# Expert stage of a four-part transformer kernel written out step by step

## Chip, cores and metric

The kernel runs on one core of a Trainium2 chip. The metric is the device time of one execution in microseconds (us); lower is better.

## The reference

`x` is one sequence of 2048 tokens by 128 channels, in f32. Four residual blocks follow one another, each on the layer norm of its input: a causal attention with 16 heads and rotary positions, a stack of two layers with local attention, an attention whose heads share one key and value, and a mixture of experts. Only the last is touched here:

```python
logits = xf @ router_w + router_b
top_w, sel = jax.lax.top_k(logits, TOP_K)            # TOP_K = 2, 8 experts
gates = jax.nn.softmax(top_w, axis=-1)
def body(i, acc):
    h = jax.nn.gelu(xf @ w1[i] + b1[i], approximate=False)   # 128 -> 512
    out_i = h @ w2[i] + b2[i]                                # 512 -> 128
    gate_i = jnp.sum(gates * (sel == i), axis=-1, keepdims=True)
    return acc + out_i * gate_i
out = jax.lax.fori_loop(0, NUM_EXPERTS, body, jnp.zeros_like(xf))
...
x = x + _L1_ffn_ref(_layernorm(x, axis=-1), ...)
```

## The kernel before

`build` (L1946) calls one function for each stage. A stage is a block with a program for each engine and hand-written semaphores; between stages all engines meet at a barrier. `x` stays in SBUF as 16 tiles of 128 tokens. The last two stages are a layer norm, `layernorm_stage` (L64, called as "ln3"), which leaves the normed input turned, `xnT` (128 channels by 2048 tokens), and `experts_stage` (L1671). A layer norm can be given a list of loads, which `load_ahead` (L54) issues on SyncE's queue (SP) and waits for at the block's end; "ln3" has none before.

The expert stage computes every expert for every token and weights the result with a gate that is zero for tokens that did not choose it. Its work falls into 32 steps, one for each expert and each of 4 groups of 512 tokens (`GROUPS`, `HB`). Values are held as a high and a low f16 half, and each product is the sum of three f16 products. Of one step:

- TensorE (PE), `hidden` (L1773): for each of 4 chunks of 128 hidden units three matmuls of 512 columns (L1780 to L1782) into PSUM bank c.
- ScalarE (ACT), L1833 and L1834: for each chunk the gelu is computed twice from the PSUM bank, once to f32 (`hf[c]`) and once to f16 (`hh`). The bank is free for the next step after the second.
- VectorE (DVE), `low` (L1882): `hf - hh`, the low half, in f16 (L1888).
- PE, `output` (L1784): 48 matmuls of 128 columns (L1792 to L1794) into bank 4 + g.
- DVE, `add` (L1890): four times `x += gate * y` (L1897).

PE runs `hidden` of the next step ahead of `output` of this one. The steps stand in a hardware loop over pairs of experts (`Fori`, four passes); at a pass's end there is no next `hidden` to put ahead, so the last `output` follows directly on the one before. GpSimd (POOL), `split` (L1926), scales the weights of an expert and makes their halves, six operations on 128x512; it may start on expert e when expert e - 2 is done, while DVE is in the steps. SP loads w1, w2 and b1 of an expert once ScalarE has finished the expert before it in the same buffers.

Ahead of the loop comes the router, one thing after the other: 9 loads (L1733 to L1742), 16 f32 matmuls for the logits (L1759), the choice of two experts and their gates on DVE with one exponential on ACT (L1841 to L1872), 16 transposes of the gates (L1765), their copies on ACT (L1819), 16 matmuls with the output biases b2 (L1770), and 4 additions of them to x (L1876). Only then do both loops start.

## Time and profile before

| | us |
|---|---|
| median of 3 runs (3238.86 to 3243.82) | 3243.6 |
| the profiled execution, its own time | 3241.41 |
| its span | 3239.7 |
| TensorE busy | 2844.2 (88%) |
| VectorE busy | 2311.4 (71%) |
| ScalarE busy | 1752.4 (54%) |
| GpSimd busy | 2070.9 (64%) |

The span runs from the first to the last instruction of the profiled execution; 1.7 us lie around it. Busy shares are averages over all stages. The layer norm ahead of the experts begins at 3008.8 us, the expert stage at 3022.0, its loop at 3049.7, and its last matmul ends at 3234.9; the rest, up to 3239.7, is the last addition and the store of `out`.

### The profile page before, as it was taken

How to read it: one execution, taken by the hardware profiler on the slowest of the kernel's cores; microseconds unless marked ns; L12 is line 12 of the kernel's file. 1: busy time of each engine (PE TensorE's matmuls, PEld its weight loads, DVE VectorE, ACT ScalarE, POOL GpSimd, SP SyncE). 2: the span in 40 equal slices, each digit the busy share in tenths (PEclk: the TensorE clock that was granted, in tenths of full speed). 3: DMA queues.
4: the chain of work that ended last, by engine and by line, in shares of the span. 5: the costliest groups of instructions: out<-in, count | busy, mean ns of one | idle time of the engine just before them, and what ended most of it. 6: DMA issues, size and time to landing. Idle time of an engine off the chain costs nothing. (4 is left out here: it accounts for less than half of the span.)

```text
span 3239.7 us, 51853 instructions
## 1 busy us (share of the span) xinstructions
PE 2844.2 (88%) x18128; PEld 1358.2 (42%) x18128; DVE 2311.4 (71%) x3159; ACT 1752.4 (54%) x3590; POOL 2070.9 (64%) x1562
## 2 busy tenths in 40 slices
PE   3899889889989577777768999999999999999698
PEld 2445445444544244445532333333333333333466
DVE  5776777677666277467557777777777777777587
ACT  3556656665665256446524555555555555555487
POOL 4788888888888455335424666666666666666332
PEclk8999999999999789889878999999999999999799
DMA  4000000000000211011000000000000000000000
GB/s 86 1 1 1 1 1 1 1 1 1 1 1 1 50 24 27 24 25 26 17 16 1 1 1 1 1 1 1 1 1 1 1 1 1 1 1 1 21 20 26
DMA packets 45811, 31.55 MB, mean 10 GB/s; under 512 B 24654, under 2 KB 38528, under 8 KB 45568
## 3 DMA queue, kind: packets, MB, share of 16 engines
q1 hardware_dynamic: 45568, 28.43, 3.8%
q8 instruction: 138, 2.26, 0.3%
q14 instruction: 105, 0.86, 0.1%
HBM read 17.94 MB, written 1.05 MB: 6 GB/s over the span
## 5 line engine op out<-in xcount | busy, mean ns | idle before, releaser
L1588 POOL TENSOR_TENSOR at_acc_pool<-at_acc_pool,at_pT 128x512 f32<-128x512 f32 x576 | 771.3, 1339 | 381.5 <-ACT at_pT L1461 362.2
L1461 ACT ACTIVATE at_pT<-ps 128x512 f32<-128x512 f32 x1024 | 556.2, 595 | 448.8 <-PE ps L1379 448.8
L627 POOL TENSOR_TENSOR at_acc<-at_acc,at_pT 128x512 f32<-128x512 f32 (+3 forms) x512 | 626.6, 1224 | 140.2 <-ACT at_pT L400 83.4
L1493 DVE TENSOR_REDUCE at_negm<-ps 128x1 f32<-128x2048 f32 x256 | 586.7, 2292 | 139.1 <-PE ps L1360 135.2
L1388 PE MATMUL ps<-at_pT,V 128*64 128x512 f32 x2048 | 495.9, 605 | 0.7 <-ACT at_pT L1461 0.7
L400 ACT ACTIVATE at_pT<-ps 128x512 f32<-128x512 f32 (+3 forms) x640 | 307.3, 533 | 244.5 <-PE ps L241 172.9
L499 DVE TENSOR_REDUCE at_negm<-ps 128x1 f32<-128x128 f32 (+15 forms) x256 | 325.4, 1281 | 102.7 <-PE ps L276 102.5
L1378 PE MATMUL ps<-at_q_hh,k_hl 128*128 128x512 f16 x1024 | 392.3, 383 | 0.6 <-ACT at_pT L1461 0.6
L1379 PE MATMUL ps<-at_q_ml,k_uh 128*128 128x512 f16 x1024 | 389.1, 380 | 0.0
L259 PE MATMUL ps<-at_pT,at_V 128*64 128x512 f32 (+3 forms) x1280 | 282.2, 544 | 0.6 <-ACT at_pT L400 0.6
L274 PE MATMUL ps<-at_k_hh,at_q_hl 128*128 128x512 f16 (+3 forms) x640 | 160.9, 350 | 83.2 <-DVE at_negm L499 82.0
L240 PE MATMUL ps<-at_q_hl,at_k_hh 128*128 128x512 f16 (+3 forms) x640 | 225.3, 352 | 7.6 <-ACT at_pT L400 7.5
L1388 PEld LDWEIGHTS ps<-at_pT,V 128*64 128x64 f32 x2048 | 124.2, 136 | 255.5 <-issue 254.3
L241 PE MATMUL ps<-at_q_hm,at_k_lm 128*128 128x512 f16 (+3 forms) x640 | 220.0, 349 | 0.0
L1378 PEld LDWEIGHTS ps<-at_q_hh,k_hl 128*128 128x128 f16 x1024 | 99.3, 97 | 273.8 <-issue 198.0
L1522 DVE TENSOR_TENSOR at_acc_dve<-at_acc_dve,at_pT 128x512 f32<-128x512 f32 x192 | 173.4, 903 | 6.0 <-ACT at_pT L1461 6.0
L1360 PE MATMUL ps<-k_hl,at_q_hh 64*128 64x512 f16 x512 | 156.6, 386 | 8.7 <-DVE at_negm L1493 7.2
L518 DVE TENSOR_REDUCE at_den<-ps 128x4 f32<-128x512 f32 x64 | 44.1, 690 | 158.8 <-PE ps L303 158.7
L1360 PE MATMUL ps<-k_uh,at_q_hh 64*128 64x512 f16 x512 | 156.6, 386 | 0.0
L1157 ACT ACTIVATE loc_probs<-ps,loc_negm 128x128 f32<-128x128 f32 x256 | 90.1, 378 | 93.3 <-DVE loc_negm L1264 93.3
L974 POOL TENSOR_TENSOR loc_sq<-loc_raw,loc_wtab 128x512 f32<-128x512 f32 x32 | 40.4, 1263 | 146.8 <-DVE loc_ss L1251 146.8
L1888 DVE TENSOR_TENSOR moe_hl<-moe_hf,moe_hh 128x512 f16<-128x512 f32 x128 | 108.8, 871 | 35.7 <-ACT moe_hh L1834 34.8
(251 smaller groups left out, 5757.2 us busy)
## 6 DMA issues: line engine op xcount, KB each, us to landing
loc_vs<-loc_v SPq DMA_DIRECT2D x64, 128.0 KB, 2.3
moe_w<-L_ffn_w SPq DMA_DIRECT2D x16, 256.0 KB, 3.0
loc_wqkv<-L_ffn_wqkv SPq DMA_DIRECT2D x3, 768.0 KB, 5.3
wo<-L_attn_wo SPq DMA_DIRECT2D x2, 512.0 KB, 9.2
wq<-L_attn_Wq SPq DMA_DIRECT2D x2, 512.0 KB, 5.5
WoD<-L_attn_Wo SPq DMA_DIRECT2D x2, 512.0 KB, 6.0
out<-x SPq DMA_DIRECT2D x4, 256.0 KB, 2.3
loc_h<-xf SPq DMA_DIRECT2D x8, 127.0 KB
```

Source lines behind the costliest of these rows:

```text
L240: nc.tensor.matmul(out, k_hh[h % 2][:, k], q_hl[h % 2][:, cols], start=True, stop=False)
L259: mm = nc.tensor.matmul(ps[a * HD:(a + 1) * HD, OB, cols], V[h % 3][:, kt, :], pT[s % RING][:, cols], start=(kt < 2), stop=(r == g and i > ...
L400: nc.scalar.activation(pT[s % RING][:, first * P:], ps[:, ST + s % 2, first * P:], ACT.Exp).then_inc(probs_ready, 1)
L499: nc.vector.tensor_reduce(negm[:, j:j + 1], banks[:, 0:(j + 1) * P], AX_X, ALU.max, negate=True).then_inc(m_taken, 1)
L627: pool.tensor_tensor(mine[:, cols], first[:, cols], pT[(s + kt) % RING][:, cols], ALU.add).then_inc(added, 1)
L1360: mm = nc.tensor.matmul(ps[:, MX + c, :], q_hh[u % 4][half, cols], k[half, keys], start=True, stop=True)
L1378: nc.tensor.matmul(out, k_hl[:, k], q_hh[u % 4][:], start=True, stop=False)
L1379: nc.tensor.matmul(out, k_uh[:, k], q_ml[u % 4][:], start=False, stop=True).then_inc(st_ready, 1)
L1388: mm = nc.tensor.matmul(ps[a * HD:(a + 1) * HD, OB, :], V[:, kt, :], pT[kt % RING][:], start=(kt < 2), stop=(kt >= NT - 2))
L1461: nc.scalar.activation(pT[kt % RING][:], ps[:, ST + kt % 2, :], ACT.Exp).then_inc(probs_ready, 1)
L1493: nc.vector.tensor_reduce(negm[u % 2][:, m:m + 1], ps[:, MX:MX + 4, :].rearrange("p b n -> p (b n)"), AX_X, ALU.max, negate=True).then_inc ...
L1588: pool.tensor_tensor(mine[:], first[:], pT[b][:], ALU.add).then_inc(added["pool"], 1)
```

## The change

The loops are gone: all 32 steps stand one after another, each engine's program without a branch, so `hidden(s + 1)` stands ahead of `output(s)` at every step but the last. The same arithmetic is done, apart from the f16 half of the hidden values, which is now rounded from the f32 gelu.

- The loads of the router, of the first two experts, of b2 and of b1 for all eight experts (15 loads, the eight of b1 with elements of 4 bytes) are given to the layer norm "ln3". The loads of experts 2 to 7 start when POOL has split what was in the buffer.
- POOL splits expert 0 first and then fills `iota`; the low half of x is made on DVE, which had been POOL's.
- PE does the logits and goes straight on to `hidden(0)`. DVE does its part of the router between the low halves of steps 0, 1 and 2; `add(0)` waits for the gates.
- ACT computes one gelu a chunk, to f32, and copies it to f16 afterwards; the bank is free after the gelu. The exponential stands after step 1, with a load of its table and one of the gelu's table around it.
- The gates are turned and the biases b2 multiplied and added in steps 3 to 6, one group of tokens in each. Group 3's transposes stand after `hidden(7)` and right ahead of its bias matmuls.

```diff
-def experts_stage(nc, stage, ps, x, xnT, const, ins, out):
+def experts_stage(nc, stage, ps, x, xnT, const, ins, pre, out):
+    STEPS = EXPERTS * GROUPS
+    HID_BANK, Y_BANK = 0, 4
+    BIAS_STEP = 3
...
+        def bias_group(s):
+            return s - BIAS_STEP if BIAS_STEP <= s < BIAS_STEP + GROUPS else None
+        def adds_with(s):
+            return s + 1 + max(0, min(s - BIAS_STEP + 1, GROUPS))
...
         @block.sync
+            for e in range(2, EXPERTS):
+                n = e % 2
+                sp.wait_ge(w_split, 2 * (e - 1))
+                sp.dma_start(w1[n][:], ins["L1_ffn_w1"][e]).then_inc(w_in[n], 16)
+                sp.dma_start(w2[n][:], ...).then_inc(w_in[n], 16)
...
         @block.tensor
+            def hidden(s):
+                if g == 0:
+                    pe.wait_ge(w_split, 2 * e + 1)
+                if e == 0:
+                    pe.wait_ge(x_split, g + 1)
+                for c in range(FCH):
+                    if s > 0:
+                        pe.wait_ge(h_out, FCH * (s - 1) + c + 1)
...
+            def output(s):
+                if g == 0:
+                    pe.wait_ge(w_split, 2 * e + 2)
+                if s == GROUPS - 1:
+                    pe.wait_ge(l_done, 1)
...
+                pe.wait_ge(h_low, FCH * s + FCH)
...
+            def turn_gates(g):
+                pe.wait_ge(gates_ready, 1)
+                pe.wait_ge(y_added, adds_with(g) if g < BIAS_STEP else adds_with(BIAS_STEP))
...
+            def biases(g):
+                pe.wait_ge(gT_out, g + 1)
...
-            with pe.Fori(0, EXPERTS // 2) as i:
-                pe.wait_ge(w_split, i * 4 + 2)
-                hidden(i, 0, 0)
-                for n in range(2):
-                    for g in range(GROUPS):
-                        if g + 1 < GROUPS:
-                            hidden(i, n, g + 1)
-                        elif n == 0:
-                            pe.wait_ge(w_split, i * 4 + 4)
-                            hidden(i, 1, 0)
-                        output(i, n, g)
+            mm.then_inc(l_ready, 1)
+            hidden(0)
+            for s in range(STEPS):
+                g = bias_group(s)
+                if g is not None and g < GROUPS - 1:
+                    turn_gates(g)
+                if s + 1 < STEPS:
+                    hidden(s + 1)
+                if g == GROUPS - 1:
+                    turn_gates(g)
+                if g is not None:
+                    biases(g)
+                output(s)
...
         @block.scalar
-                            nc.scalar.activation(hf[c][:], ps[:, c, :], ACT.Gelu, bias=b1[n][:, c:c + 1], scale=1 / W_UNIT)
-                            nc.scalar.activation(hh[g % 2][c][0][:], ps[:, c, :], ACT.Gelu, bias=b1[n][:, c:c + 1], scale=1 / W_UNIT)\
-                                .then_inc(h_out, 1)
+            def gelu(s, c):
+                act.wait_ge(h_ready, FCH * s + c + 1)
+                if s > 0:
+                    act.wait_ge(h_low, FCH * (s - 1) + c + 1)
+                nc.scalar.activation(hf[c][:], ps[:, HID_BANK + c, :], ACT.Gelu, ...).then_inc(h_out, 1)
+            def high(s, c):
+                act.wait_ge(h_out, FCH * s + c + 1)
+                if s > 1:
+                    act.wait_ge(y_ready, s - 1)
+                nc.scalar.activation(h_h[s % 2][c][:], hf[c][:], ACT.Copy).then_inc(h_hi, 1)
...
+            for s in range(STEPS):
+                if bias_group(s - 1) is not None:
+                    g = bias_group(s - 1)
+                    act.wait_ge(gT_turned, g + 1)
+                    nc.scalar.activation(gT[:, QG * g:QG * g + QG, :], ...).then_inc(gT_out, 1)
+                for c in range(FCH):
+                    gelu(s, c)
+                    if c > 0:
+                        high(s, c - 1)
+                high(s, FCH - 1)
+                if s == 1:
+                    act.wait_ge(gap_ready, 1)
+                    nc.scalar.activation(egap[:], gap[:], ACT.Exp).then_inc(egap_ready, 1)
...
         @block.vector
+            add(0)
+            for s in range(1, STEPS):
+                if s + 1 < STEPS:
+                    low(s + 1)
+                if bias_group(s) is not None:
+                    add_biases(bias_group(s))
+                add(s)
...
         @block.gpsimd
+            def split(e):
+                if e >= 2:
+                    pool.wait_ge(w_in[n], 32 * (e // 2))
+                    pool.wait_ge(y_ready, GROUPS * (e - 1))
...
+            split(0)
+            for e in range(EXPERTS):
+                pool.memset(iota[:, e:e + 1], float(e)).then_inc(iota_ready, 1)
+            pool.wait_ge(iota_ready, EXPERTS)
+            for e in range(1, EXPERTS):
+                split(e)
...
 def build(nc, ins, out):
-                layernorm_stage(nc, ps, x, xn, xnT, ident, "ln3")
+                loads3 += [(pre["b1"][:, e, :], ins["L1_ffn_b1"][e].rearrange("(k p) -> p k", p=P)) for e in range(EXPERTS)]
+                layernorm_stage(nc, ps, x, xn, xnT, ident, "ln3", loads=loads3)
```

The first place where the order matters is PE at the start of the expert stage. Before (`moe_gates` are the gates, `moe_gT` the turned gates, `moe_b` with them b2):

```order
L1759 MATMUL ps<-moe_rw,xnT 128x8 x16
L1765 MATMUL ps<-ident,moe_gates 8x128 x16
L1770 MATMUL ps<-moe_b,moe_gT 128x128 x16
L1798 UNCONDITIONAL_BRANCH
L1798 ISA
L1777 ISA
L1780 MATMUL ps<-moe_x_h,moe_w_h 128x512
```

and now:

```order
L1793 MATMUL ps<-moe_rw,xnT 128x8 x16
L1751 MATMUL ps<-moe_x_h,moe_w_h 128x512
L1752 MATMUL ps<-moe_x_l,moe_w_h 128x512
L1753 MATMUL ps<-moe_x_h,moe_w_l 128x512
L1751 MATMUL ps<-moe_x_h,moe_w_h 128x512
```

The transposes and the bias matmuls, 32 instructions that need the gates, no longer stand between the logits and the first hidden matmul.

The second is DVE, which has the router's work. Before, in one piece, with the four additions of the biases behind it:

```order
L1841 TENSOR_TENSOR moe_logits<-ps,moe_rb 128x128
L1845 MAX moe_top<-moe_logits 128x8 x16
L1848 MAX_INDEX moe_topi<-moe_top,moe_logits 128x8 x16
L1850 CAST moe_topf<-moe_topi 128x32
L1852 TENSOR_TENSOR moe_gap<-moe_top 128x16
L1855 TENSOR_SCALAR moe_esum<-moe_egap 128x16
L1857 RECIPROCAL moe_g<-moe_esum 128x16
L1859 TENSOR_TENSOR moe_g<-moe_g,moe_egap 128x16
L1863 TENSOR_TENSOR moe_hot<-moe_topf,moe_iota 128x128 x2
L1868 TENSOR_TENSOR moe_hot<-moe_hot,moe_g 128x128 x2
L1870 TENSOR_TENSOR moe_gates<-moe_hot 128x128
L1872 TENSOR_SCALAR moe_gates_u<-moe_gates 128x128
```

and now, from the last low half of step 1 (`moe_hl_3`) to the first of step 2; the logits, the maxima, the indices and the gap stand ahead of this piece, on either side of step 0's low halves:

```order
L1849 TENSOR_TENSOR moe_hl_3<-moe_hf,moe_hh_3 128x512
L1894 TENSOR_TENSOR moe_hot<-moe_topf,moe_iota 128x128 x2
L1897 TENSOR_SCALAR moe_esum<-moe_egap 128x16
L1899 RECIPROCAL moe_g<-moe_esum 128x16
L1901 TENSOR_TENSOR moe_g<-moe_g,moe_egap 128x16
L1905 TENSOR_TENSOR moe_hot<-moe_hot,moe_g 128x128 x2
L1907 TENSOR_TENSOR moe_gates<-moe_hot 128x128
L1909 TENSOR_SCALAR moe_gates_u<-moe_gates 128x128
L1861 SCALAR_TENSOR_TENSOR x<-ps,moe_gates_u,x 128x128 x4
L1849 TENSOR_TENSOR moe_hl_0<-moe_hf,moe_hh_0 128x512
```

The low halves of step 2 are now behind the second half of the gates and behind `add(0)`, and with them `output(2)` on PE.

The third is ACT around the exponential, now:

```order
L1823 ACTIVATE moe_hh_3<-moe_hf 128x512
L1841 ACT_TABLE_LOAD
L1841 ACTIVATE moe_egap<-moe_gap 128x16
L1815 ACT_TABLE_LOAD
L1815 ACTIVATE moe_hf<-ps,moe_b 128x512 x2
L1823 ACTIVATE moe_hh_0<-moe_hf 128x512
```

Before, the exponential stood ahead of the loop, with no table load of its own. Now it stands between the last copy of step 1 and the first gelu of step 2. No table load stands between a gelu and a copy.

## Rows read from the trace of the kernel before

**Rows 1.** Windows over the stage: busy time by engine, PE clock, DMA share.
```profile
core 0: us, PE busy (x) PEld busy (x) DVE busy (x) ACT busy (x) POOL busy (x), PEclk, DMA share, GB/s
3022.00:3049.70 27.70, 14.57 (x80) 12.73 (x80) 11.52 (x63) 5.12 (x13) 17.83 (x25) 0.56 0.16 40
3076.10:3234.90 158.80, 148.02 (x1672) 105.64 (x1669) 124.65 (x221) 131.81 (x220) 49.36 (x36) 1.00 0.08 22
```

**Rows 2.** Chain of work that ended last, ahead of the loop: start, length, what.
```profile
3022.87 2.46 DMA moe_b<-L_ffn_b
3025.37 7.01 PE ps L1759 x32
3033.90 2.19 DVE moe_topi L1848 x16
3037.29 0.86 DVE moe_esum L1855
3042.13 3.54 PE ps L1765 x16
3045.67 4.14 PE ps L1770 x32
```

**Rows 3.** Timeline, PE: start, length, matmul, wait in brackets; first matmuls of sections.
```profile
3049.73 0.61 PE L1780 MATMUL ps<-moe_x_h,moe_w_h 128*128 128x512 f16 x1
3052.26 0.42 PE L1780 MATMUL ps<-moe_x_h,moe_w_h 128*128 128x512 f16 x1
...
3073.45 0.22 PE L1792 MATMUL ps<-moe_w_h,moe_hh 128*128 128x128 f16 x1
3076.13 0.38 PE L1780 MATMUL ps<-moe_x_h,moe_w_h 128*128 128x512 f16 x1
3078.72 0.22 PE L1792 MATMUL ps<-moe_w_h,moe_hh 128*128 128x128 f16 x1
...
3084.34 0.22 PE L1792 MATMUL ps<-moe_w_h,moe_hh 128*128 128x128 f16 x1 [0.19 <-DVE moe_hl L1888]
3093.38 0.23 PE L1792 MATMUL ps<-moe_w_h,moe_hh 128*128 128x128 f16 x1 [0.93 <-DVE moe_hl L1888]
```

**Rows 4.** Timeline, ACT: casts, table load, both gelus of one chunk.
```profile
3022.02 2.19 ACT L1814 ACTIVATE moe_x_h<-xnT 128x512 f16<-128x512 f32 x4 [1.27 <-PEq L51]
...
3050.74 1.28 ACT L1833 ACT_TABLE_LOAD   x1 [4.07 <-DVE moe_hot L1880]
3052.03 0.69 ACT L1833 ACTIVATE moe_hf<-ps,moe_b 128x512 f32<-128x512 f32 x1
3052.62 0.68 ACT L1834 ACTIVATE moe_hh<-ps,moe_b 128x512 f16<-128x512 f32 x1
```

**Rows 5.** Timeline, DVE: additions, low halves alone, low halves beside POOL's split.
```profile
3062.05 1.12 DVE L1897 SCALAR_TENSOR_TENSOR x<-ps,moe_gates_u,x 128x128 f32<-128x128 f32 x4
...
3085.15 2.56 DVE L1888 TENSOR_TENSOR moe_hl<-moe_hf,moe_hh 128x512 f16<-128x512 f32 x4
...
3100.54 7.89 DVE L1888 TENSOR_TENSOR moe_hl<-moe_hf,moe_hh 128x512 f16<-128x512 f32 x6 [0.18 <-ACT moe_hh L1834]
```

**Rows 6.** Windows where PE falls idle before the layer norm; columns as in Rows 1.
```profile
3006.00:3008.00 2.00, 0.77 (x7) 0.57 (x6) 1.12 (x4) 0.00 (x0) 0.00 (x0) 0.99 0.00 0
3008.00:3010.00 2.00, 0.00 (x0) 0.00 (x0) 1.20 (x7) 0.00 (x0) 0.10 (x1) 0.50 0.00 0
```

**Rows 7.** Timeline, PE: eight f32 matmuls of 128x128 at the full clock.
```profile
3005.64 1.13 PE L1406 MATMUL ps<-WoD,at_oT 128*128 128x128 f32 x8 [1.09 <-DVE at_rden L1536]
```

**Rows 8.** Loads: L1742's landing; end of the layer norm; an earlier stage's 13 loads.
```profile
DMA to landing us min/median/max: 2.9/3.5/4.4
...
3020.15 0.60 ACT L127 ACTIVATE xnT<-ps 128x512 f32<-128x512 f32 x1 [0.74 <-PE ps L120]
...
1108.57 2.39 SPq L866 DMA_DIRECT2D wq<-L_attn_Wq  x2
...
1124.14 0.33 SPq L871 DMA_DIRECT2D loc_qks<-L_ffn_q_scale  x1
```

**Rows 9.** Window of densest branch-free code, in the first attention; columns as in Rows 1.
```profile
120.00:130.00 10.00, 9.70 (x92) 6.76 (x91) 1.80 (x5) 9.24 (x23) 8.99 (x8) 1.00 0.01 2
```

More of the change, by code:

```diff
@@ L1766, in _ @@
+            def turn_gates(g):
+                pe.wait_ge(gates_ready, 1)
+                pe.wait_ge(y_added, adds_with(g) if g < BIAS_STEP else adds_with(BIAS_STEP))
+                for m in range(QG):
+                    mm = nc.tensor.transpose(ps[0:EXPERTS, Y_BANK + g, m * P:(m + 1) * P], gates[:, QG * g + m, :], const["ident"][:])
                 mm.then_inc(gT_turned, 1)
-            for g in range(GROUPS):
+            def biases(g):
                 pe.wait_ge(gT_out, g + 1)
                 for m in range(QG):
-                    mm = nc.tensor.matmul(ps[:, 4 + g, m * P:(m + 1) * P], gT[:, QG * g + m, :], b2[:], start=True, stop=True)
+                    mm = nc.tensor.matmul(ps[:, Y_BANK + g, m * P:(m + 1) * P], gT[:, QG * g + m, :], b2[:], start=True, stop=True)
@@ L1784, in output @@
-            def output(i, n, g):
-                u = n * GROUPS + g
-                pe.wait_ge(y_added, i * (2 * GROUPS) + (u + 1))
-                pe.wait_ge(h_low, i * (2 * NH) + ((u + 1) * FCH + HBANKS))
-                for m in range(QG):
-                    for c in range(FCH):
-                        out_ = ps[:, 4 + g, m * P:(m + 1) * P]
-                        (h_h, h_l), (w_h, w_l), cols = hh[g % 2][c], w2_hl[n], slice(m * P, (m + 1) * P)
-                        nc.tensor.matmul(out_, h_h[:, cols], w_h[:, c, :], start=(c == 0), stop=False)
-                        nc.tensor.matmul(out_, h_h[:, cols], w_l[:, c, :], start=False, stop=False)
-                        mm = nc.tensor.matmul(out_, h_l[:, cols], w_h[:, c, :], start=False, stop=(c == FCH - 1))
-                mm.then_inc(y_ready, 1)
@@ L1797, in _ @@
[L1797 to L1808 removed]
+            for t in range(NT):
+                mm = nc.tensor.matmul(ps[:, Y_BANK + 3, t * EXPERTS:(t + 1) * EXPERTS], xnT[:, t * P:(t + 1) * P], rw[:], start=True, stop=True)
@@ L1837, in _, with low, add @@
         @block.vector
         def _(dve):
+            def low(s):
+                for c in range(FCH):
+                    dve.wait_ge(h_hi, FCH * s + c + 1)
+                    nc.vector.tensor_tensor(h_l[s % 2][c][:], hf[c][:], h_h[s % 2][c][:], ALU.subtract).then_inc(h_low, 1)
+            def add(s):
+                e, g = divmod(s, GROUPS)
+                dve.wait_ge(y_ready, s + 1)
+                if s == 0:
+                    dve.wait_ge(gates_u_ready, 1)
+                if s >= GROUPS:
+                    dve.wait_ge(y_added, adds_with(BIAS_STEP + g) - 1 if e == 1 else adds_with(s - GROUPS))
+                for m in range(QG):
+                    t = QG * g + m
+                    op = nc.vector.scalar_tensor_tensor(out=x[:, t, :], in0=ps[:, Y_BANK + g, m * P:(m + 1) * P], scalar=gates_u[:, t, e:e + 1],
+                                                        in1=x[:, t, :], op0=ALU.mult, op1=ALU.add)
+                op.then_inc(y_added, 1)
@@ new lines, in add_biases @@
+            def add_biases(g):
+                rows = x[:, QG * g:QG * g + QG, :]
+                dve.wait_ge(b_ready, g + 1)
+                dve.wait_ge(y_added, adds_with(g) if g < BIAS_STEP else adds_with(BIAS_STEP))
+                nc.vector.tensor_tensor(rows, ps[:, Y_BANK + g, :].rearrange("p (t c) -> p t c", c=C), rows, ALU.add).then_inc(y_added, 1)
+            for g in range(GROUPS):
+                cols = slice(g * HB, (g + 1) * HB)
+                dve.wait_ge(x_hi, g + 1)
+                nc.vector.tensor_tensor(x_l[:, cols], xnT[:, cols], x_h[:, cols], ALU.subtract).then_inc(x_split, 1)
@@ L1852, in _ @@
             nc.vector.tensor_tensor(gap[:], top[:, :, 1], top[:, :, 0], ALU.subtract).then_inc(gap_ready, 1)
+            low(1)
+            dve.wait_ge(topf_ready, 1)
+            dve.wait_ge(iota_ready, EXPERTS)
+            for n in range(2):
+                nc.vector.tensor_tensor(hot[n][:], topf[:, :, n:n + 1].to_broadcast([P, NT, EXPERTS]),
+                                        iota[:].unsqueeze(1).to_broadcast([P, NT, EXPERTS]), ALU.is_equal).then_inc(hot_ready, 1)
             dve.wait_ge(egap_ready, 1)
@@ L1902, in _ @@
-            with dve.Fori(0, EXPERTS // 2) as i:
-                low(i, 0, 0)
-                for n in range(2):
-                    for g in range(GROUPS):
-                        if g + 1 < GROUPS:
-                            low(i, n, g + 1)
-                        elif n == 0:
-                            low(i, 1, 0)
-                        add(i, n, g)
+            add(0)
[5 more added lines that the diff above has]
+                add(s)
```

190 lines of the change are left out of this document (59 added, 131 removed).

## The prediction

> **What bounds the kernel now.** I read the busy shares, then windows over the expert stage, then the chain of waits ahead of its loop, then each engine's timeline in the loop. Only this stage and the layer norm ahead of it are touched, 231 us of 3239.7. Its first 27.7 us do no expert's work: PE is busy for half of them, at a mean clock of 0.56 [rows 1]. The chain there is a single file through loads, logits, DVE, transposes and bias matmuls [rows 2]. In the loop PE is the bound: `output` takes 3076.13 - 3073.45 = 2.68 us, `hidden` 3078.72 - 3076.13 = 2.59, together 5.27 a step [rows 3]. ACT's eight gelus come 3052.62 - 3052.03 = 0.59 apart and less, some 4.6 a step [rows 4]; DVE's four low halves take 2.56 and its additions 1.12, 3.7 a step [rows 5]. From the end of step 3 (3076.1) to the last matmul (3234.9) 28 steps take 158.8 us [rows 1], where 28 x 5.27 = 147.6 would do; 11.2 us are waits, by far the most of them at the ends of passes of the loop.
>
> All times below count from the stage's start at 3022.0. Before, step 3's output ends at 54.1 and the last at 212.9.
>
> **A: the first four steps.** The router's matmuls have their data at once, so they run from 0.1 to 7.1 (7.01 long, rows 2). Meanwhile ACT casts x until 2.2 [rows 4], POOL splits w1 and DVE takes x's low half: four operations at 7.89 / 6 = 1.3 us beside POOL [rows 5], done by 6. All of that hides under the logits. `hidden(0)` starts at 7.1 with PE at half clock: before, six matmuls took 3052.26 - 3049.73 = 2.53 there, 0.42 each, until the clock rose [rows 3]. Six at 0.42 and six at 0.215 end at 11.0. ACT's gelus follow at 8.5 to 11.1, its last copy ends near 12.9; its table is loaded ahead, under the logits.
>
> DVE comes out of the maxima at 8.8 and takes step 0's low halves from 11.0. POOL splits expert 1 at that time, so they cost 1.3 each: 16.2. `output(0)` runs from 16.3 to 19.0. DVE goes on with the indices (2.19), the cast and the gap to 19.5, and step 1's low halves at 0.64 each to 22.0; `hidden(2)` lies in between and `output(1)` runs from 22.1 to 24.8. ACT has finished step 1 at 18.1, loads the exponential's table (1.28), waits for the gap, loads the gelu's table and starts step 2 at 21.1, done at 25.7. DVE now has the rest of the gates, 3042.13 - 3037.29 = 4.9 us [rows 2], to 27.0, `add(0)` to 28.2 and step 2's low halves to 30.7. So `output(2)` can't start before 30.8 and PE stands idle for 3.4 us after `hidden(3)`. Then 33.5; step 3's low halves are ready at 34.3, under the transposes of group 0 and `hidden(4)`; with group 0's bias matmuls `output(3)` ends at 40.5. Against 54.1 that is **13.6 us** won. Without contention in step 0 it would be 16; with PE at half clock for `output(2)`, the transposes and `hidden(4)` 8.5.
>
> **B: the bias work moved into steps 4 to 6.** It cost 3.54 + 4.14 for four groups [rows 2], mostly at half clock, 1.9 a group. Eight f32 matmuls take 1.13 at full clock [rows 7] and four transposes some 0.6: 1.7 a group. Group 0 is in A; the other three cost 5.1 on PE, since PE is the bound. ACT's copy (0.6) and DVE's addition (0.7) hide: both engines have over 0.6 us a step to spare, and the steps are longer here. Group 3 has nothing between transposes and bias matmuls, so PE waits for ACT's copy, 0.9. Together **-6.0** (bounds -4 and -7).
>
> **C: no ends of passes.** The waits of 11.2 us go except two kinds. POOL's split of each of six experts still slows the low halves; before this cost 0.35 where it fell inside a pass (`output` at 3084.34 after 2.94 us for `hidden` instead of 2.59, rows 3); one of the six falls into the longer bias steps: 5 x 0.35 = 1.8. And the last `output` has no `hidden` ahead: 1.1, as at 3093.38 (0.93 waited, rows 3). **8.3 us** won, bounds 7 and 9.5.
>
> **D: the loads in the layer norm.** ACT ends it at 3020.75 [rows 8]. SP issues 15 loads from 3008.8. At 0.5 us each, its pace in the expert stage (nine in 4.4 us), the last goes out at 3015.8; with b1's slowest landing, 4.4 [rows 8], it is there at 3020.2, half a microsecond ahead, and SP's wait and the barrier may take **-0.4**. Nothing better than 0 is possible, as the norm's own work stays. The other bound is the earlier stage whose 13 loads, small elements among them, took 1124.14 - 1108.57 = 15.6 us [rows 8], 1.2 each: 15 would end at 3026.8 and cost 6.
>
> The Trainium skill, page DMA: Bandwidth & Descriptors, section Rules for kernel authors, speaks against this part: a non-contiguous last dimension costs a descriptor for each element, so the eight b1 loads are 4096 of them ahead of a barrier. By that rule D would lie near its far bound and the sum at about 3234; the landing times above are of the same load, one at a time, and I keep to them.
>
> **E: ACT's second gelu becomes a copy.** The cast of x, also f32 to f16 from SBUF, ran four times in 2.19 [rows 4], 0.55 each, as long as a gelu. ACT isn't the bound, so this is worth 0. Its use is that a bank comes free after one operation instead of two; PE waited little for it except at the ends of passes, which C holds. The additional chain gelu, copy, low half, next gelu is some 2.6 us a chunk in a step of 5.27. The weight loads, now issued an expert earlier, are off the path: POOL waits for `y_ready` at the same place.
>
> **Sum.** 13.6 - 6.0 + 8.3 - 0.4 = 15.5 us. The profiled execution took 3241.41 and would take 3225.9; the median of the runs is 2.2 higher, so I say **3228.1**.
>
> **Rivals.**
> 1. *The first steps stay slow.* PE's clock falls to half once it stands idle, as before the layer norm, from 0.99 to 0.50 [rows 6], and A has a gap of 3.4 us. At half clock `output(2)`, the transposes and `hidden(4)` take twice their 6 us, A is 8.5 and the time 3233. For it: rows 6. Against it: gaps of under 2 us in the loop left the clock at 1.00 [rows 1].
> 2. *The layer norm is held by the loads*, D at its bound of 6: 3234. For it: the 15.6 us of rows 8. Against: that stage moved over 2 MB, this one half of it.
> 3. *ACT becomes the bound.* Each copy waits on a count that ACT itself sets, each gelu on one of DVE. If an operation can't start before its predecessor has ended and signalled, the pitch is not 0.57 but the length, 0.69 to 0.72, and a step takes 8 x 0.70 = 5.6 instead of 5.27: 28 x 0.33 = 9 us back, 3237, on the edge of no change. Against: L1833 waits on two counts before and keeps its pitch.
> 4. *Slower: code no longer comes from a loop.* PE reads about 3900 instructions once instead of 480 matmuls and their weight loads four times over. If it stood still at each block of code, some 15 of them, for as long as a small transfer takes to land (2.9 us, the shortest of rows 8, as the nearest price), 44 us would be lost and the time 3272. It turns the sign from 1.0 us a block. For it: nothing before asks for so many instructions so fast, 114 matmuls in 10 us. Against: branch-free code in the first attention ran 92 in 10 us at 97% busy [rows 9].
>
> On rival 4 the Trainium skill, page Runtime: NRT & Kernel Launch, section Instruction fetch mechanics, says that straight code is streamed ahead, a boundary mostly hidden, and that taken branches are what costs. By that rule rival 4 costs nothing and the sum stands; the trace agrees as far as rows 9 go.
>
> That the change doesn't do what it says is excluded for the order, which shows the logits directly followed by hidden matmuls.
>
> **How the numbers follow.** The forecast (3224 to 3231) has 0.62, rival 1 0.16, rival 2 0.07, rival 3 0.07, rival 4 0.08. A measurement of this kernel tells about 0.2%, 6.5 us, from no change. Faster by over 0.2% (below 3237.1): 0.62 + 0.16 + 0.07 and a third of rival 3, 0.87. Within: 0.05. Slower: 0.08. The range takes in A's upper bound and C's (3 us more, so 3220 with the spread of the runs) and goes up to 3236, which holds rivals 1 and 2; outside are rivals 3 and 4.
>
> **What would show it.** The first hidden matmul some 7 us after the stage's start, `output(0)` near 16, an idle PE of about 3 us ahead of `output(2)` and none over 1 us from step 7 on, steps of 5.27 us, a layer norm that ends within 1 us of the old one. Against me would be: a pitch of ACT over 0.65, waits of PE of the kind "issue" at regular distances, a stage start after 3024, or a clock of 0.50 after step 2.

## The result, and the profile after

The changed kernel takes 3215.95 us (median of 4 runs, 3211.69 to 3218.12) against 3242.03 for the kernel before (4 runs, 3238.86 to 3243.82): ratio 0.9919, 95% interval 0.9902 to 0.9936, that is 21 to 32 us. A second comparison, with 6 and 11 runs, gave 0.9922 (0.9908 to 0.9935). The prediction had the direction and most of the mechanisms; the gain is 26 us where it said 15.5, and the time lies 4 us below its range.

Below, "the stage" is the time from ACT's first cast of x to the end of the last matmul, read from one trace: 3022.02 to 3235.05 before, 213.0 us, and 3020.89 to 3211.87 after, 191.0. It resolves what whole runs can't, since the stages ahead, whose code is the same, end anywhere from 3016.2 to 3023.3 in the traces of this study.

Windows over the stage of the changed kernel, in the columns of [rows 1]: up to the gates, around the first output, and from the end of step 3's output to the last matmul.

```profile
core 0: us, PE busy (x) PEld busy (x) DVE busy (x) ACT busy (x) POOL busy (x), PEclk, DMA share, GB/s
3020.89:3043.90 23.01, 20.60 (x116) 14.97 (x117) 18.54 (x72) 16.96 (x27) 16.20 (x21) 0.71 0.16 47
3036.00:3042.00 6.00, 4.99 (x52) 4.66 (x53) 5.96 (x41) 5.56 (x9) 1.80 (x2) 0.72 0.28 89
3058.80:3211.90 153.10, 151.00 (x1707) 110.08 (x1703) 116.31 (x224) 124.74 (x219) 49.35 (x36) 1.00 0.07 20
```

The first 23 us now keep PE busy for 20.6, where the first 27.7 held 14.57 [rows 1]. In the last row PE stands for 2.1 us in all; before it was 10.8 [rows 1].

PE's timeline after: start, length, first matmul of each section, wait in brackets. L1793 is the logits, L1751 `hidden`, L1772 `output`, L1782 the transposes, L1789 the bias matmuls.

```profile
3020.91 6.97 PE L1793 MATMUL ps<-moe_rw,xnT 128*128 128x8 f32 x32 [1.93 <-PEq L51]
3027.73 0.59 PE L1751 MATMUL ps<-moe_x_h,moe_w_h 128*128 128x512 f16 x1
3037.01 0.22 PE L1772 MATMUL ps<-moe_w_h,moe_hh 128*128 128x128 f16 x1 [2.40 <-DVE moe_hl L1849]
3041.32 0.38 PE L1751 MATMUL ps<-moe_x_h,moe_w_h 128*128 128x512 f16 x1
3043.91 0.22 PE L1772 MATMUL ps<-moe_w_h,moe_hh 128*128 128x128 f16 x1
...
3049.18 0.22 PE L1772 MATMUL ps<-moe_w_h,moe_hh 128*128 128x128 f16 x1
...
3058.76 0.60 PE L1782 MATMUL ps<-ident,moe_gates 128*8 128x128 f32 x4
...
3076.41 1.15 PE L1789 MATMUL ps<-moe_b,moe_gT 8*128 8x128 f32 x8 [0.68 <-ACT moe_gT L1832]
...
3209.03 0.22 PE L1772 MATMUL ps<-moe_w_h,moe_hh 128*128 128x128 f16 x1 [0.93 <-DVE moe_hl L1849]
```

`hidden(0)` starts 6.8 us into the stage, `output(0)` at 16.1 after a wait of 2.40, and takes 4.31 us to the next section, at half clock (1.2 GHz instead of 2.4) for most of it; the second window has a mean of 0.72. The outputs of steps 1 and 2 (3043.91, 3049.18) follow without a wait. Step 3's output ends at 3058.76, 37.9 us in; before, at 54.1.

The chain of waits shows what holds `output(0)`: ACT's pairs of gelu (L1815) and copy (L1823), then three low halves of DVE beside POOL's split, 1.35 us each.

```profile
3031.17 0.52 ACT moe_hh L1823
3031.69 0.58 ACT moe_hf L1815
3032.27 0.53 ACT moe_hh L1823
3032.82 4.06 DVE moe_hl L1849 x3
```

DVE's timeline behind it: the cast of the indices, step 1's low halves, and the gates.

```profile
3039.08 0.18 DVE L1887 CAST moe_topf<-moe_topi 128x32 f32<-128x32 uint32 x1
...
3039.27 2.49 DVE L1849 TENSOR_TENSOR moe_hl<-moe_hf,moe_hh 128x512 f16<-128x512 f32 x4
3041.68 0.49 DVE L1894 TENSOR_TENSOR moe_hot<-moe_topf,moe_iota 128x128 f32<-128x128 f32 x2
3042.08 0.17 DVE L1897 TENSOR_SCALAR moe_esum<-moe_egap 128x16 f32<-128x16 f32 x1
...
3042.78 0.49 DVE L1905 TENSOR_TENSOR moe_hot<-moe_hot,moe_g 128x128 f32<-128x128 f32 x2
3043.31 0.29 DVE L1907 TENSOR_TENSOR moe_gates<-moe_hot 128x128 f32<-128x128 f32 x1
```

The comparison (L1894), which stood behind esum before, now stands ahead of it. From its start to the gates' end it takes 3043.60 - 3041.68 = 1.9 us, where the same operations took 4.8 before (3042.13 - 3037.29, [rows 2]); esum alone took 0.86 there, 0.17 here. POOL's split of expert 1 had ended at 3037.9.

The loads in the layer norm: SP's timeline, the router's first load, the weights' four, b1's eight; then the last copy of the norm on ACT.

```profile
3007.65 0.35 SPq L60 DMA_DIRECT2D moe_rw<-L_ffn_router_w  x1
...
3008.89 1.83 SPq L60 DMA_DIRECT2D moe_w<-L_ffn_w  x4
3010.78 5.55 SPq L60 DMA_DIRECT2D moe_b<-L_ffn_b  x8
...
3019.02 0.60 ACT L127 ACTIVATE xnT<-ps 128x512 f32<-128x512 f32 x1 [0.73 <-PE ps L120]
```

The norm took 3020.88 - 3007.65 = 13.2 us, as before (3008.8 to 3022.0). Its loads are issued by 3016.3.

### The profile page after: what moved, and what is told of

Same layout as the page of the kernel before. It is cut to its first block and busy times, and to the rows that moved or that the text cites. A ratio compares the mean times of both kernels' runs of the same rounds, so it can differ in the third digit from the quotient of the medians.

```text
span 3216.3 us, 51289 instructions
## 1 busy us (share of the span) xinstructions
PE 2837.0 (88%) x18128; PEld 1356.7 (42%) x18128; DVE 2302.8 (72%) x3159; ACT 1744.4 (54%) x3585; POOL 2066.5 (64%) x1558
## 3 DMA queue, kind: packets, MB, share of 16 engines
HBM read 17.94 MB, written 1.05 MB: 6 GB/s over the span
## 5 line engine op out<-in xcount | busy, mean ns | idle before, releaser
L1379 PEld LDWEIGHTS ps<-at_q_ml,k_uh 128*128 128x128 f16 x1024 | 100.4, 98 | 79.4 <-issue 20.8
L974 POOL TENSOR_TENSOR loc_sq<-loc_raw,loc_wtab 128x512 f32<-128x512 f32 x32 | 40.4, 1261 | 145.3 <-DVE loc_ss L1251 145.3
```

The costliest lines, as they stand in the source:

```text
L1379: nc.tensor.matmul(out, k_uh[:, k], q_ml[u % 4][:], start=False, stop=True).then_inc(st_ready, 1)
```

## The experiments

The stage by trace, us, one trace each; the changed kernel has 191.0 (191.0 again in both repetitions). In its three traces and in the run with the loads back, TensorE's clock fell at `output(0)`, which took 4.0 to 4.3 us. In all the other runs `output(0)` ran at full clock, in 2.7 us. With that the changed kernel's stage would be 191.0 - 1.6 = 189.4, an estimate, and the runs at full clock are held against it.

| run | stage | ratio to the kernel before (95%) |
|---|---|---|
| loads back in the stage | 195.6 | 0.9941 (0.9925 to 0.9958) |
| router ahead of the steps | 201.0 | 0.9942 (0.9926 to 0.9959) |
| two gelus | 191.1 | 0.9923 (0.9906 to 0.9939) |
| kernel before, passes joined | 202.6 | 0.9969 (0.9958 to 0.9979) |
| POOL kept busy | 193.6 | |
| split 1 after step 0's low halves | 191.6 | |
| split 1 after the gates | 191.2 | |
| w2 of split 1 late | 189.2 | |
| group 3's transposes early | 188.7 | |
| no bias work | 182.4 | |
| logits parted | 188.3 | |
| logits parted, w2 late, transposes early | 187.5 | 0.9896 (0.9879 to 0.9912) |

### Why the first steps won more: POOL kept busy

```diff
             for e in range(1, EXPERTS):
                 split(e)
+                if e == 1:
+                    for j in range(6):
...
+                        pool.tensor_tensor(spare[:], xnT[:, 0:FF], const["ones"][:].to_broadcast([P, FF]), ALU.mult).then_inc(spared, 1)
```

> The changed kernel with six more operations of 128x512 on POOL, into a tile that nobody reads, after its split of expert 1, so that POOL works on while DVE computes the gates of the router (3042.08 to 3043.87 in the trace of after, 1.8 us). Theory (the gates were sized wrong because the rows of before stood beside POOL): the small operations cost as before, the casts some 0.8 us instead of 0.18, the comparison 1.3 instead of 0.49, the gates together 4 to 5 us; low halves beside them some 1.3 us each; output(2) then starts late by the difference, and the stage is 3 to 5 us longer than its 190.7 us from start to last matmul. Rival (the gates are short because they no longer wait on other engines' single file, whatever POOL does): gates stay at 1.8 us, and the stage within 0.5 us of 190.7.

DVE's timeline of this run, then its row of POOL's spare operations and PE's waits.

```profile
3039.41 0.95 DVE L1888 CAST moe_topf<-moe_topi 128x32 f32<-128x32 uint32 x1
...
3040.38 5.02 DVE L1850 TENSOR_TENSOR moe_hl<-moe_hf,moe_hh 128x512 f16<-128x512 f32 x4
3045.32 1.32 DVE L1895 TENSOR_TENSOR moe_hot<-moe_topf,moe_iota 128x128 f32<-128x128 f32 x2
3046.56 0.16 DVE L1898 TENSOR_SCALAR moe_esum<-moe_egap 128x16 f32<-128x16 f32 x1
```

```profile
3038.17 8.12 POOL L1950 TENSOR_TENSOR moe_spare<-xnT,ones 128x512 f32<-128x512 f32 x6
```

```profile
3037.34 0.22 PE L1773 MATMUL ps<-moe_w_h,moe_hh 128*128 128x128 f16 x1 [1.07 <-DVE moe_hl L1850]
3045.45 0.23 PE L1773 MATMUL ps<-moe_w_h,moe_hh 128*128 128x128 f16 x1 [2.68 <-DVE moe_hl L1850]
```

Beside POOL the cast of 32 columns takes 0.95 us instead of 0.18, the comparison 1.32 instead of 0.49, and each low half about one operation of POOL, 8.12 / 6 = 1.35; esum, behind POOL's last (3046.29), is short again. So what a small operation of DVE costs does hang on POOL, as the theory has it. But most of the damage was step 1's low halves (5.02 us instead of 2.49), one step earlier than expected, while the gates from esum on ran behind POOL and were as short as in the changed kernel: `output(1)` waited 2.68 and `output(2)` 1.13. The stage is 4.2 longer than 189.4. Step 3's output ended 40.4 us into the stage, so A, the prediction's term for the first four steps, would be 54.1 - 40.4 = 13.7. That this is all but the 13.6 predicted is in part chance, as that sum had the gates beside POOL and step 1's low halves free of it. The Trainium skill, page SBUF — State Buffer, section SBUF: two separate sides, says that a DVE operation with two SBUF inputs and one of POOL that reads SBUF exclude each other for a whole instruction; the trace agrees for the low halves, 1.35 us and not a share of it.

### Where the split could go instead

```diff
                 n = e % 2
+                if e == 1:
+                    pool.wait_ge(h_low, FCH)
```

> The changed kernel, but POOL starts its split of expert 1 only after DVE's low halves of step 0. Theory (POOL beside DVE stretched those from 0.65 to 1.3 us each, held output(0) by 2.4 us and let PE's clock fall to half): low(0) takes 2.6 us, output(0) starts some 2 us earlier, at about 14 us, and runs at full clock in 2.7 us instead of 4.3; but the split now lies beside the gates, which cost 3 to 5 us instead of 1.8 and may make output(2) wait by up to 3. Stage between 3.6 us shorter and 1 us longer than 190.7. Rival (DVE is slow there by itself, or PE's clock is low whatever happens): output(0) stays near 16.1 and 4.3 us, stage as it was.

`output(0)` came 1.4 us earlier and at full clock, but `output(1)` waited 2.03 for low halves beside the split (5.14 for four), and `output(2)` 1.26 for what DVE did behind them. Stage 191.6: nothing won, and 2.2 lost against 189.4. With the wait on `gates_ready, 1` instead:

> The changed kernel, but POOL starts its split of expert 1 only when the gates are ready. Theory: as in the run with the split after step 0's low halves, low(0) is free of POOL and output(0) starts at about 14 us at full clock; here the gates too stay at 1.8 us, and the split falls beside the low halves of steps 2 and 3, which cost at most 0.3 us each time. Stage 2 to 4 us shorter than 190.7. Rival: expert 1's weights come too late for hidden(4), which then starts over 1 us late, and the gain is lost.

Its DVE timeline and PE's wait, in step 2:

```profile
3044.86 5.81 DVE L1849 TENSOR_TENSOR moe_hl<-moe_hf,moe_hh 128x512 f16<-128x512 f32 x4
```

```profile
3050.72 0.23 PE L1772 MATMUL ps<-moe_w_h,moe_hh 128*128 128x128 f16 x1 [3.26 <-DVE moe_hl L1849]
```

The theory missed: low halves beside the split cost 3.3 us, not 0.3, and there was no room for them in step 2. Stage 191.2, 1.8 longer than 189.4. And only half of the split late, w2, until step 2's low halves are done:

```diff
+                    if e == 1 and f == 1:
+                        pool.wait_ge(h_low, 3 * FCH)
                     if f == 1:
```

> The changed kernel, but POOL does only w1 of its split of expert 1 at once, and w2 after step 2's low halves. Theory (what the first steps lose is DVE's low halves of step 0 beside POOL, and step 3 on is where DVE has room): low(0) costs 0.65 an operation from its third on, output(0) waits 0.8 us instead of 1.6 to 2.4, output(1) and output(2) wait for nothing, output(4) isn't held by w2: stage 0.8 to 1.6 us shorter than 189.4 to 191.0 (the lower is the changed kernel's own with its clock at full in output(0)). Rival: as in the two runs in which the whole split was late, a later output waits as long, no gain.

`output(0)` waited for nothing, `output(2)` waited 0.93, and the stage, 189.2, is within 0.2 of the 189.4 for the changed kernel. So the rival has the time right, but not for its reason. ACT's timeline of this run, then DVE's:

```profile
3041.39 1.28 ACT L1841 ACT_TABLE_LOAD   x1
3042.68 0.22 ACT L1841 ACTIVATE moe_egap<-moe_gap 128x16 f32<-128x16 f32 x1
3042.91 1.28 ACT L1815 ACT_TABLE_LOAD   x1
```

```profile
3047.12 0.69 DVE L1849 TENSOR_TENSOR moe_hl<-moe_hf,moe_hh 128x512 f16<-128x512 f32 x1 [0.40 <-ACT moe_hh L1823]
...
3051.51 3.28 DVE L1849 TENSOR_TENSOR moe_hl<-moe_hf,moe_hh 128x512 f16<-128x512 f32 x3 [0.33 <-ACT moe_hh L1823]
```

In step 2 DVE itself waited twice for a copy of ACT, 0.40 and 0.41 us. ACT ran without a pause from step 0's last gelu to there, 2.8 us of it the exponential with its two table loads. The half of the split that was moved lay beside step 3's low halves (3.28 us for three) and `output(3)` waited for nothing. So in steps 0 to 2 DVE has no slack for the split, and once the split is out of them ACT holds `output(2)` at nearly the same time (26.5 us into the stage; 26.7 in the runs at full clock with the split where it was).

### Taking back one part at a time

The loads in the stage again, issued by SP at its start, with semaphores of their own:

```diff
+            with nc.allow_non_contiguous_dma(reason="some are biases, a few KB"):
+                for j, (dst, src) in enumerate(loads3):
+                    sp.dma_start(dst, src).then_inc(r_in if j < 3 else w_in[(j - 3) // 2] if j < 7 else b_in, 16)
...
+            pe.wait_ge(r_in, 48)
```

> The changed kernel with its 15 loads issued in the expert stage again, as before, b1 last. Theory: logits wait for the router's weights and POOL's split of expert 0 for w1; the first logits matmul starts some 2.5 to 4 us after the stage's start instead of at 0.1, and everything after it moves with it: 2.5 to 4 us slower, ratio to the kernel before about 0.993. The layer norm is the same length, 13.2 us, with and without the loads. Rival (the loads hide elsewhere): time as after.

The logits started 3.3 us in (3024.17 against 3020.89), and the stage is 4.6 longer. The other 1.3 is ACT's load of the gelu's table. In the changed kernel it stands behind the casts of x, under the logits; here, behind the added wait for b1, it came only when the first chunk of `hidden(0)` was done:

```profile
3032.55 1.28 ACT L1820 ACT_TABLE_LOAD   x1 [9.47 <-PE ps L1757]
```

TensorE's clock also rose later in `hidden(0)` (5.15 us in all instead of 4.30), but that isn't it: `hidden(0)` took 5.3 and 5.1 us in the runs without bias work and with early transposes further down, and `output(0)` still started at 16.1 there. In the layer norm ACT waited 11.87 us for its first copy, 11.86 with the loads: they cost it nothing.

The router and the biases ahead of the steps (PE's part of the edit):

```diff
             mm.then_inc(l_ready, 1)
+            for g in range(GROUPS):
+                turn_gates(g)
+            for g in range(GROUPS):
+                biases(g)
             hidden(0)
```

> The changed kernel with its loads in the layer norm and its joined steps, but the router all ahead: logits, gates, transposes, bias matmuls, then the first hidden. It undoes parts A and B together. Theory: the chain logits, maxima, indices, gates, transposes, copies, bias matmuls and additions lies open again, without the loads in front; PE idles for most of some 12 us, and the first steps don't: by A + B as measured (16.2 - 5.6 = 10.6 us, of which the loads' 2.5 to 4 stay won) 6 to 8 us slower than after, ratio 0.994. Rival (what was won in A is only the loads): within 2 us of after.

PE's timeline, transposes and bias matmuls:

```profile
3036.84 3.58 PE L1778 MATMUL ps<-ident,moe_gates 128*8 128x128 f32 x16 [9.12 <-DVE moe_gates L1904]
...
3040.34 7.19 PE L1785 MATMUL ps<-moe_b,moe_gT 8*128 8x128 f32 x32
```

10.0 us longer than the changed kernel (11.6 with its clock at full in `output(0)`, as here), more than expected: PE waited 9.12 us for the gates, and then the bias matmuls ran at half clock throughout, 7.19 us where the kernel before had 4.14 [rows 2]. 3 us of the 10 are that. The ratio can't tell this run from the one before it; the stages do.

The passes joined, in the kernel before and without any other part:

```diff
-            with pe.Fori(0, EXPERTS // 2) as i:
-                pe.wait_ge(w_split, i * 4 + 2)
-                hidden(i, 0, 0)
+            for i in range(EXPERTS // 2):
+                if i == 0:
+                    pe.wait_ge(w_split, 2)
+                    hidden(0, 0, 0)
...
+                        elif i + 1 < EXPERTS // 2:
+                            pe.wait_ge(w_split, (i + 1) * 4 + 2)
+                            hidden(i + 1, 0, 0)
```

> The kernel before with its four passes written out and the first hidden of the next pass put ahead of the last output of this one, and nothing else: part C alone. Theory by the corrected count (27 hiddens and 28 outputs between the fourth output and the end, so 13.8 us of waits before): 11 to 12 us faster than before, ratio 0.9965. Rival, the prediction's own count (11.2 us of waits, 8.3 won): 8 us faster, ratio 0.9974. The stage time in the profile tells them apart better than the ratio.

Windows of this kernel, first pass's step 3 to the end:

```profile
3078.28:3226.00 147.72, 146.26 (x1671) 106.33 (x1668) 121.16 (x222) 128.31 (x217) 50.34 (x36) 1.00 0.09 25
```

147.7 us against 158.8 [rows 1]: 11.1 won, the corrected count and not the prediction's. The stage is 10.4 shorter, as step 3's output ended 0.8 later into it (54.9 instead of 54.1), with `hidden(0)` and `hidden(1)` 0.6 us of that, as the clock rose later in them. The ratio alone (7 to 14 us) could not tell the two counts apart.

The second gelu in place of the copy:

```diff
-                nc.scalar.activation(h_h[s % 2][c][:], hf[c][:], ACT.Copy).then_inc(h_hi, 1)
+                nc.scalar.activation(h_h[s % 2][c][:], ps[:, HID_BANK + c, :], ACT.Gelu, bias=b1[:, s // GROUPS, c:c + 1], scale=1 / W_UNIT).then_inc(h_hi, 1)
...
-                        pe.wait_ge(h_out, FCH * (s - 1) + c + 1)
+                        pe.wait_ge(h_hi, FCH * (s - 1) + c + 1)
```

> The changed kernel with the second gelu read from PSUM again in place of the copy, so that a bank is free only after it. Theory: the time doesn't change (within 1 us): ACT's pitch is 0.57 for a gelu and 0.52 for a copy, 0.4 us a step, and ACT isn't the bound. Rival (the copy is what shortened the loop, since a bank comes free half a microsecond earlier): some 0.3 us a step, 8 to 10 us slower.

191.1 against 191.0 looks like nothing, and the ratio is that of the changed kernel. But here `output(0)` ran at full clock, so the stage to hold it against is 189.4: the second gelu costs 1.7 us, more than the 1 us expected, and far less than the rival's 8 to 10. 1.05 of it lie at `output(0)`, which started 17.18 us into the stage instead of 16.13, 0.5 at the five later splits (a `hidden` beside one took 2.95 instead of 2.85 us), 0.2 at the last output. The first shows in the rows of step 0's first low half and of POOL's operation beside it, here and then in the changed kernel:

```profile
3028.69 1.15 POOL L1935 TENSOR_TENSOR moe_w_l<-moe_w,moe_w_h 128x512 f16<-128x512 f32 x1
3028.71 6.14 DVE L1849 TENSOR_TENSOR moe_hl<-moe_hf,moe_hh 128x512 f16<-128x512 f32 x4 [2.36 <-ACT moe_hh L1823]
```

```profile
3031.72 0.69 DVE L1849 TENSOR_TENSOR moe_hl<-moe_hf,moe_hh 128x512 f16<-128x512 f32 x1 [2.31 <-ACT moe_hh L1823]
3031.76 1.66 POOL L1935 TENSOR_TENSOR moe_w_l<-moe_w,moe_w_h 128x512 f16<-128x512 f32 x1
```

A gelu takes 0.06 us longer than a copy there (0.68 against 0.62). With it DVE's first low half came 0.02 us after POOL's operation had started and all four went at POOL's pace; with the copy it came 0.04 us ahead of it and took 0.69. That microsecond is a matter of which engine was first.

The bias work left out (`bias_group` returns None always, and the waits on `y_added` follow):

> The changed kernel without the experts' output biases: steps 3 to 6 have no transposes of the gates, no copies of them, no bias matmuls and no additions of biases. The part left out is the gates times b2. Theory (PE is the bound there, so B is what PE does and nothing else): four groups of four transposes at 0.44 and eight bias matmuls at 1.08, plus the 0.68 wait, in all 6.8 us less stage than the changed kernel's 191.0; ACT and DVE bring nothing. Rival (the bias steps give POOL's first splits and DVE room, and without them the low halves come late): 5 us or less, with a new wait of PE ahead of an output between steps 3 and 8.

182.4, so 8.6 less; 1.6 of it is `output(0)` at full clock (2.68 us instead of 4.31), which is ahead of the edit, and 7.0 are the bias work. A sixth `hidden` now took 2.86 us beside POOL's split, which the longer bias steps had hidden, so PE's own part is 7.2. The bias work as PE's time alone holds.

### Waits that were left

```diff
-                if g is not None and g < GROUPS - 1:
+                if g is not None:
                     turn_gates(g)
                 if s + 1 < STEPS:
                     hidden(s + 1)
-                if g == GROUPS - 1:
-                    turn_gates(g)
```

> The changed kernel with the four transposes of group 3's gates ahead of hidden(7), as in the other groups, instead of behind it, so that ACT's copy of them lies under hidden(7). Theory: the 0.68 us for which PE waits for that copy at 3075 go, and the stage is 0.7 us shorter than 190.7; nothing else moves. Rival: ACT is now late for its gelus of step 7 and PE waits for them or for the low halves instead, stage as it was.

The 0.68 went. The stage is 2.3 shorter, but 1.63 of that is `output(0)`, again ahead of the edit, here at full clock.

```diff
-            for t in range(NT):
-                mm = nc.tensor.matmul(ps[:, Y_BANK + 3, t * EXPERTS:(t + 1) * EXPERTS], xnT[:, t * P:(t + 1) * P], rw[:], start=True, stop=True)
-            mm.then_inc(l_ready, 1)
+            for t in range(10):
+                logit(t)
             hidden(0)
+            for t in range(10, NT):
+                mm = logit(t)
+            mm.then_inc(l_ready, 1)
```

> The changed kernel with hidden(0) put after ten of the router's sixteen logits groups, the other six behind it, and DVE's low halves of step 0 ahead of the maxima. Theory (PE waits ahead of output(0) because hidden(0) comes after 6.9 us of logits and ACT and DVE take 5 us for a step's first halves): output(0)'s wait goes, output(0) starts at 14 us instead of 16.1, nothing else waits, stage 2 us shorter than 189.4. Rival: the indices and the gates come 2 us later against the steps, so output(1) or output(2) waits for low halves behind them, and the stage is as it was.

`output(0)` started 13.6 us in, but waits of 0.53, 0.79 and 0.29 stand ahead of the first three outputs: 1.1 us won against the changed kernel at full clock, half of what was expected, since DVE's work comes no earlier than its sum allows. All three edits together:

> The logits parted, w2 of expert 1's split late and group 3's transposes early, together. Theory (the three waits are separate): by 0.7 + 0.8 + 2 some 3 us shorter than the changed kernel, stage 186 to 187, ratio to the kernel before 0.991 or just under. Rival (only the transposes' 0.7 are left, the rest moves to a later wait): stage 188.7, ratio 0.9915.

PE's waits in the first three outputs:

```profile
3031.38 0.22 PE L1772 MATMUL ps<-moe_w_h,moe_hh 128*128 128x128 f16 x1 [0.54 <-DVE moe_hl L1853]
...
3037.60 0.23 PE L1772 MATMUL ps<-moe_w_h,moe_hh 128*128 128x128 f16 x1 [0.79 <-DVE moe_hl L1853]
...
3043.34 0.23 PE L1772 MATMUL ps<-moe_w_h,moe_hh 128*128 128x128 f16 x1 [0.29 <-DVE moe_hl L1853]
```

Stage 187.5, 3.5 less than the changed kernel; 3210.95 us median (3208.86 to 3212.67), ratio 0.9896. It is the fastest version, though the two intervals still touch (0.9879 to 0.9912 against 0.9908 to 0.9935); the stages tell them apart. Between the two theories: 0.7 of the transposes, some 1.1 of the parted logits, 1.6 of the clock. The late w2 adds no more than 0.1 (188.3 less 0.7 is 187.6).

### The remaining microseconds: both kernels profiled again

> The kernel before, unchanged, profiled again. If the runs differ in the stages ahead of the expert stage by chance, its expert stage takes 213.0 us again within 1.5, and starts anywhere between 3016 and 3024. If the kernel before has a slower way to that stage, it starts after 3021 again, as in its first trace (3022.0) and in the run with the passes joined (3023.3).

> As the other repetition of the kernel before: expert stage 213.0 within 1.5; its start between 3016 and 3024 by chance, or after 3021 again.

> The changed kernel, unchanged, profiled again. Ratio to the kernel before 0.9925 +- 0.001 if the expert stage's 22 to 23.5 us are all that was won; 0.9918 if the stages ahead of it are some 3 to 4 us faster too. Expert stage 189.3 us with PE at full clock in output(0), 191.0 with it at half clock as in the first trace.

> As the other repetition of the changed kernel: expert stage 189.3 or 191.0, start between 3016 and 3024.

The changed kernel's stage was 191.0 both times, starting at 3016.2. The kernel before had 217.1 (start 3021.2) and 212.4 (3017.9). The 217.1 was outside what was expected. Windows of that trace around the ends of its second and third pass, and PE's first output there:

```profile
3144.00:3156.00 12.00, 9.85 (x72) 6.24 (x71) 10.14 (x12) 9.12 (x17) 6.83 (x5) 0.86 0.00 0
3193.00:3204.00 11.00, 8.61 (x67) 5.61 (x65) 9.65 (x12) 7.92 (x14) 6.11 (x5) 0.84 0.00 0
```

```profile
3150.24 0.22 PE L1792 MATMUL ps<-moe_w_h,moe_hh 128*128 128x128 f16 x1 [1.48 <-DVE moe_hl L1888]
...
3154.55 0.38 PE L1780 MATMUL ps<-moe_x_h,moe_w_h 128*128 128x512 f16 x1
```

Behind two ends of passes the clock fell, and the output took 3154.55 - 3150.24 = 4.31 us instead of 2.68. So an end of a pass costs the wait and, at two of the nine in the three traces, 1.6 us of clock. In the joined passes neither that wait nor such a fall is seen. Over three traces each, the stage is 214.2 before and 191.0 after: 23.2.

## Why the prediction was wrong in size

**A, the first four steps** (13.6; measured 54.1 - 37.9 = 16.2). The logits at the start, hidden work under the router's choice and `output(0)` at 16.3 came as worked out (16.1). The step that failed is "DVE now has the rest of the gates, 3042.13 - 3037.29 = 4.9 us, to 27.0": those rows stood beside POOL's split, and here POOL had ended, so it was 1.9. The cast and the gap ahead of them, put at 1.1 by the same mistake, took 0.3. The idle 3.4 us ahead of `output(2)` never came; it started at 28.3 instead of 30.8. Against that stands a loss that the sum did not have: the clock fell at `output(0)`, 1.6 us. At full clock A would have been 17.8, so the miss of the mechanism is 4.2 us, and the 2.6 by which the number is off owe something to luck.

**B, the bias work** (-6.0; measured -5.6). A step with a group took 6.89 us instead of 5.27, so a group cost 1.6 instead of 1.7, and the wait of group 3 was 0.68 instead of 0.9. That the bias matmuls of the kernel before ran "mostly at half clock" was a misreading, as their 4.14 us for 32 are less than four times the 1.08 of eight at full clock here.

**C, the ends of passes** (8.3; measured 11.4 in the pair of traces, 11.1 alone). The step that failed is the count "28 x 5.27 = 147.6": from the end of step 3's output there are 28 outputs but only 27 hiddens, 28 x 2.68 + 27 x 2.59 = 145.0, so the waits were 13.8 and not 11.2. What stays was near: five splits cost 0.26 each instead of 0.35, and the last output cost the 1.1 allowed (0.93 of it the wait in the row).

**D, the loads** (-0.4; measured 0). The eight b1 loads took 5.55 us to issue, 0.69 each, more than the 0.5 taken, and were still done ahead of the norm's end. The Trainium skill, page DMA: Bandwidth & Descriptors, section Rules for kernel authors, has a descriptor for each element in such a load; the trace agrees as far as b1's loads are slower to issue than the weights' (0.69 against 0.46 each), but nothing waited for them, and the -6 that the prediction made of that rule did not come.

**E, the copy** (0; measured 1.7 by the run with two gelus, held against the changed kernel at the same clock). ACT's pitch is 0.58 and 0.53, and ACT is not the bound of a step, but DVE's low halves hang on when ACT's copies end. "ACT isn't the bound, so this is worth 0" failed. The 1.7 is no term beside the others: 1.05 of it lie in A and 0.7 in C, in the splits and the last output.

The four terms A to D make 22.0, as the traces do (22.05); the prediction's made 15.5. So of the 12.2 us between 3228.1 and 3215.95, 6.5 lie in the terms: 2.6 in A, 0.4 in B, 3.1 in C, 0.4 in D. Another 1.6 lie in the kernel before, whose median was 3243.6 for the prediction and is 3242.03 beside the result. The last 4.0 are the medians' 26.1 less the stage's 22.05. Of these the stage has 1.1 over three traces each, most of all by the clock behind the ends of passes (23.2 instead of 22.05). The other 3 would lie ahead of the stage: starts at 3022.0, 3021.2 and 3017.9 before, 3020.9, 3016.2 and 3016.2 after, same code but for the loads in the norm. That difference, 2.6 in the means, is no larger than the spread within either, and the interval of the ratio holds 23 us as well as 26, so it is not shown that there is anything to explain. The step from the sum to the forecast missed too: it added 2.2 us for the median, and this time the profiled execution (3218.12) stood 2.2 above it.

**The rivals.** The clock (rival 1) fell at another place and for less. The loads (rival 2) held nothing. ACT (rival 3) did not become the bound. Code out of a loop (rival 4) showed no waits of the kind "issue" at regular distances, and joining the passes alone, which writes the same steps out, won what the waits were worth. The Trainium skill, page Runtime: NRT & Kernel Launch, section Instruction fetch mechanics, says that straight code is fetched ahead; the traces agree.

## What to carry to other kernels

A duration belongs to its neighbours: before a row is used at another place, see what POOL did beside it, and price DVE's operations by that, down to those of 16 columns. When waits are found as a span less a count of steps, count each kind of section from the timeline, since a pipeline of two has one fewer of the leading kind. Where an engine has no slack, as DVE here in steps 0 to 2, work of a neighbour that blocks it can't be hidden by moving it within those steps. And before two single traces are held against each other, take out a fall of the clock that only one of them has: 1.6 us of it hid what the copy was worth.

## What the runs showed of the hardware

DVE's index search went on at 0.15 to 0.16 us an operation beside POOL, in the same stretch (the run with POOL kept busy) in which low halves took 1.3 instead of 0.65 and the cast 0.95 instead of 0.18.

The length of PE's idle time alone doesn't say whether its clock falls. `output` ran at half clock after waits of 1.48, 1.73, 2.14, 2.40, 2.50 and 2.78 us, and at full clock after 1.50, 1.66, 1.73 and 1.82 (ends of passes), 2.16, 2.68 and 3.26. What else decides it was not found. The same matmuls of `hidden(0)` took from 4.0 to 5.3 us, as the clock rose sooner or later in them. In the six traces in which `output(0)` starts at 16.1 the two go together: where `hidden(0)` took 4.2 to 4.6 us, the wait was 2.14 to 2.50 and the clock fell (three traces); where it took 5.1 to 5.3, the wait was 1.07 to 1.63 and it did not (three traces).

Which of DVE and POOL starts first decides by hundredths of a microsecond: step 0's first low half took 0.69 us when it started 0.04 ahead of POOL's operation, and POOL's took 1.66 instead of 1.15.
